# Masked copies handed to other engines, the shared expert's products moved a stage ahead, and a new order of the value products, in a twelve-block network on eight cores

## The chip, the cores and the metric

The kernel runs as one program on the 8 cores of one Trainium2 chip. Each core has its own TensorE (PE), VectorE (DVE), ScalarE (ACT), GpSimd (POOL) and SyncE (SP), its own on-chip memory SBUF and its accumulation memory PSUM, here used as eight banks of 128 partitions by 512 fp32. The input holds 32 sequences of 256 tokens with 128 features; each core takes four of them, 1024 tokens, and needs nothing of the others. The metric is the device time of the slowest core, in microseconds.

## The reference

The network adds twelve sublayers to the residual x, each on the layer norm of x (attention in full, each feed-forward by half):

```python
x = x + 0.5 * L0_ffn(ln(x)); x = x + L0_attn(ln(x)); x = x + 0.5 * L0_ffn(ln(x))
x = x + 0.5 * L1_ffn(ln(x)); x = x + L1_attn(ln(x)); x = x + 0.5 * L1_ffn(ln(x))
x = x + 0.5 * L2_ffn(ln(x)); x = x + L2_attn(ln(x)); x = x + 0.5 * L2_ffn(ln(x))
x = x + 0.5 * L3_ffn(ln(x)); x = x + L3_attn(ln(x)); x = x + 0.5 * L3_ffn(ln(x))
```

Four of them are touched here:

- L1_ffn: each token chooses the one of 8 experts with the largest score (argmax); y = x + x @ expert_w[chosen].
- L2_ffn: shared = silu(x @ Sg) * (x @ Su) @ Sd for every token, and 16 routed experts, each silu(x @ Wg) * (x @ Wu) @ Wd with hidden size 64; softmax of x @ Wr gives the probabilities, the two largest per token are the weights.
- L2_attn: one head of 128 features, softmax(q k^T / sqrt(128)) v over 256 tokens.
- L3_attn: 16 heads of 8 features; weights = (rotated q . rotated k) / (q . k) with q, k = elu + 1, out = weights v, then an output product.

## The kernel before

On a core x lies in SBUF as 8 tiles of 128 tokens. The feed-forward stages work on 4 tiles (512 tokens) in a turn, so there are two turns; the attentions work batch by batch (NB = 4). The program runs in stages: 5 is the second L1_ffn, 6 the first L2_ffn, 7 the attention of L2 (`att2`), 10 holds the second L2_ffn, the first L3_ffn and the attention of L3 (`att3`), 11 the last feed-forward. Each stage is a block with a hand-written instruction list for every engine. Engines signal each other by semaphores, and all of them meet in a barrier at the end of a block (L185 in the rows). Within an engine the written order is the order of execution; nothing is rearranged. So that a stage can open with work in hand, its predecessor runs its beginning in its own tail: norm of the first 4 tiles, their transposes (L402), the routing scores (L524) and, for L2_ffn, the whole routing. That is the object `side`: `shift` (L531, L533), exponentials on ACT (L537), `first` (L542 to L913), `second` (L552 to L558) and `split` (L566 to L576), the last four of them on DVE in some 26 short steps of 128x64.

**Stage 5 (`ffn1`).** For each turn PE makes for each of 8 experts the product of the 4 tiles with its weight (L872, four matmuls, one bank; 7 banks in rotation). DVE copies each under the mask of the choice into a buffer `kept` (L785, the masked copy, in order of the experts) and adds `kept` to x (L791). A product waits for the copy that frees its bank. In the last turn, `side` steps stand between the copies, one after each expert. DVE holds the norm's xn (L349) after the copy of expert 0, PE the transposes L402 after product 2.

**Stage 6 and the L2_ffn in stage 10.** There are 9 items in a turn: item 0 is the shared expert (both matrices in `sgu`, 128 columns of hidden), the other 8 are pairs of routed experts. An item is a pair of matmuls of 512 columns for gate and up (L1055, L1056 in stage 6, L2231, L2232 in stage 10), tanh on ACT (L1011, L2161), products on DVE (L954, L956; L2070, L2072), for the routed ones a weight per token that `pick` spreads (L1052, L2226) from `wT`, a multiplication on POOL (L999, L2129), and the down product. PE begins the stage by turning the weights (L582); DVE casts them to `wT` (L587), and a `pick` waits for that.

**Stage 7 (`att2`).** In each batch's turn DVE takes row maxima of the scores (L1213), ACT the exponentials (L1275), PE transposes them (L1335) and makes the output (L1345), and DVE adds it to x (L1221). In turn NB - 2 it also takes the norm statistics for the next stage (L327 and after), behind the maxima of the last batch. POOL then makes 1/sigma (L364), DVE xn, PE L402.

**Stage 10's `att3`.** Heads go in pairs. For a pair, PE makes denominators and numerators (L2025), ACT inverts, DVE makes a correction `miss` (L2292) and the weights `w` (L2303), POOL for three heads of four the second term `w_fix` = miss * w (L2346); for the fourth DVE makes the corrected `w` itself (L2310). `values` then sums over two blocks of keys, for both heads of the pair, w^T v (L2438) and w_fix^T v (L2441) into `o_b`. Each matmul is 32 columns wide, so that the pair's two heads fill different groups of 32 output rows. Before, the order is block by block: head 0's w and w_fix, head 1's w and w_fix. There are 32 pairs in the stage.

## Time and profile before

| | us |
|---|---|
| median of 3 runs | 762.03 |
| lowest and highest | 761.91, 762.71 |
| profiled execution | 762.58 |
| its span (core 4, the slowest) | 760.8 |
| spans of the other cores | 751.8 to 758.1 |

| engine, core 4 | busy us | share |
|---|---|---|
| PE | 648.7 | 85% |
| DVE | 463.4 | 61% |
| ACT | 312.9 | 41% |
| POOL | 218.1 | 29% |

A timeline row gives the start in us from the start of the core's span, the duration from the first to the last of the grouped instructions, engine and line, what is written from what, the count, and in brackets the idle time of the engine before it with the engine and line that ended it. An fp32 matmul is two records in PE's rows (x4 transposes apart). The granted clock (PEclk) is TensorE's, as a share of 2.4 GHz.

### The profile page before, as it was taken

To read this page: it belongs to the slowest core of one execution; us is meant where nothing else is said; L and a number is where in the kernel's file an instruction comes from. 1 tells how busy PE (TensorE), PEld (TensorE's weight loads), DVE (VectorE), ACT (ScalarE), POOL (GpSimd) and SP (SyncE) were. 2 spreads that over 40 slices of the span, in tenths; PEclk is the share of its full clock that TensorE was granted. 3 is DMA by queue.
4 is the path that set the end of the run, shared out by engine and by line. 5 is a ranking of instruction groups with operands and counts; after the bars stand their busy time and mean duration, and the time that the engine had idled before them with its cause. 6 is when DMAs were issued, how large, how long until landed. Compare 5 with 4: busy or idle time off the path is not lost. (4 is left out here: it accounts for less than half of the span.)

```text
span 760.8 us, 16488 instructions; the slowest of 8 cores (751.8 to 760.8 us)
## 1 busy us (share of the span) xinstructions
PE 648.7 (85%) x6744; PEld 443.9 (58%) x6744; DVE 463.4 (61%) x1087; ACT 312.9 (41%) x652; POOL 218.1 (29%) x194
## 2 busy tenths in 40 slices
PE   3899999877789898988886998669898779888887
PEld 2676776666477676766773556535455435444444
DVE  5676666648243535444376863557755588797955
ACT  1366656433335352533101322413223467566531
POOL 2223070001020201011001342113313568787550
PEclk9899999878999999999878999969998879899999
DMA  6600000010000000000000000000000324332100
GB/s 202 227 2 3 1 3 2 1 42 1 1 3 1 3 2 3 2 3 3 2 1 0 1 1 0 1 0 1 1 1 0 103 85 130 96 109 87 60 2 28
DMA packets 16235, 23.07 MB, mean 30 GB/s; under 512 B 1776, under 2 KB 12400, under 8 KB 16032
## 3 DMA queue, kind: packets, MB, share of 16 engines
q1 hardware_dynamic: 14320, 21.11, 8.9%
q8 instruction: 53, 0.87, 0.5%
q10 hardware_dynamic: 1840, 0.92, 0.4%
q14 instruction: 22, 0.18, 0.1%
HBM read 18.35 MB, written 3.67 MB: 29 GB/s over the span
## 5 line engine op out<-in xcount | busy, mean ns | idle before, releaser
L2346 POOL TENSOR_TENSOR att_w_fix<-att_miss,att_w 128x512 f32<-128x512 f32 x48 | 65.7, 1382 | 29.1 <-DVE att_w L2303 29.1
L1613 ACT ACTIVATE att_prob<-bank,att_low 128x256 f32<-128x256 f32 x128 | 50.2, 475 | 14.6 <-DVE att_low L1463 11.8
L2612 POOL TENSOR_TENSOR att_moved<-att_masked,att_low 128x408 f32<-128x408 f32 x16 | 13.9, 868 | 141.3 <-DVE att_low L2563 141.3
L1463 DVE TENSOR_REDUCE att_low<-bank 128x4 f32<-128x1024 f32 x32 | 39.1, 1223 | 23.9 <-PE bank L1704 23.8
L2025 PE MATMUL bank<-att_q_rows,att_k_rows 72*128 72x256 bf16 x256 | 40.2, 289 | 15.8 <-DVE att_miss L2292 9.7
L2438 PE MATMUL bank<-att_w,att_v 128*32 128x256 f32 x256 | 47.2, 408 | 2.1 <-POOL att_w_fix L2346 1.3
L2025 PEld LDWEIGHTS bank<-att_q_rows,att_k_rows 72*128 72x128 bf16 x256 | 22.3, 101 | 37.3 <-DVE att_miss L2292 13.8
L1698 PE MATMUL bank<-att_k,att_q_heads 64*64 64x256 f32 x512 | 40.2, 389 | 1.4 <-DVE att_q_steps L1421 0.7
L1992 ACT ACTIVATE att_inv<-bank 128x512 f32<-128x512 f32 x64 | 34.8, 598 | 14.2 <-PE bank L2025 14.2
L2441 PE MATMUL bank<-att_w_fix,att_v 128*32 128x256 f32 x192 | 40.3, 390 | 0.0
L2746 PE MATMUL bank<-mix,prob_spread 128*102 128x128 f32 x256 | 33.1, 284 | 7.9 <-DVE prob_spread L2583 7.5
L872 PE MATMUL bank<-wt,ffn_xT 128*128 128x128 f32 x256 | 36.9, 312 | 3.3 <-PEq L185 3.3
L2161 ACT ACTIVATE att_th<-bank 128x512 f32<-128x512 f32 x24 | 14.3, 597 | 58.6 <-PE bank L2232 58.6
L872 PEld LDWEIGHTS bank<-wt,ffn_xT 128*128 128x128 f32 x256 | 35.9, 227 | 3.8 <-issue 3.8
L2555 DVE COPY att_v<-bank 102x512 f32<-102x512 f32 x16 | 11.1, 692 | 44.0 <-PE bank L2723 44.0
L1996 ACT ACTIVATE att_inv<-att_inv 128x512 f32<-128x512 f32 x64 | 37.0, 636 | 0.0
L1718 PE MATMUL bank<-const,att_prob 128*128 128x128 f32 x256 | 36.0, 284 | 1.0 <-DVE att_probT L1457 1.0
L2070 DVE SCALAR_TENSOR_TENSOR att_hid<-att_th,bank 128x512 f32<-128x512 f32 x24 | 16.4, 684 | 32.1 <-ACT att_th L2161 32.1
L2746 PEld LDWEIGHTS bank<-mix,prob_spread 128*102 128x102 f32 x256 | 30.3, 175 | 9.4 <-DVE prob_spread L2583 8.3
L2666 ACT COPY att_mixed<-bank 102x512 f32<-102x512 f32 x32 | 18.8, 586 | 41.2 <-PE bank L2746 37.6
L2292 DVE SCALAR_TENSOR_TENSOR att_miss<-bank,att_inv 128x512 f32<-128x512 f32 x48 | 31.3, 678 | 5.2 <-ACT att_inv L1996 5.2
L2735 PE MATMUL bank<-att_k,q_spread 128*32 128x51 f32 x2048 | 29.2, 210 | 5.4 <-issue 2.7
(407 smaller groups left out, 1514.8 us busy)
## 6 DMA issues: line engine op xcount, KB each, us to landing
att_q_rows<-parts_dram SPq DMA_DIRECT2D x48, 96.0 KB
att_k_rows<-parts_dram SPq DMA_DIRECT2D x48, 96.0 KB
parts_dram<-att_parts SPq DMA_DIRECT2D x7, 384.0 KB, 2.8
wqkv<-in_L_attn_w_qkv_dram SPq DMA_DIRECT2D x1, 1536.0 KB, 10.3
const<-in_const_dram SPq DMA_DIRECT2D x1, 588.0 KB, 4.0
wd<-in_L_ffn_Wd_dram SPq DMA_DIRECT2D x1, 576.0 KB, 8.6
ffn_raw_int<-in_ffn_w_dram SPq DMA_DIRECT2D x1, 576.0 KB, 4.3
x_all<-in_L_attn_x_dram ACTq DMA_DIRECT2D x2, 256.0 KB, 4.5
```

What stands on the lines that cost most here:

```text
L872: last = pe.matmul(y_b[n % BANKS][:, k * P:(k + 1) * P], xT[:, t, k * P:(k + 1) * P], g["wt"][:, WE1 + e, :], start=True, stop=True)
L1463: dve.tensor_reduce(low[:, u % 2, :], unit_b[u % 2].rearrange("p half two c -> p (half two) c"), AX.X, ALU.max, negate=True).then_inc(low_ ...
L1613: last = act.activation(prob[:, u % 2, two, half, :], unit_b[u % 2][:, half, two, :], ACT.Exp, bias=low[:, u % 2, 2 * half + two:2 * half ...
L1698: pe.matmul(unit_b[u % 2][cols, half, two, :], q_heads[rows, t % 2, 4 * u + 2 * two + m, :, :].rearrange("p h i -> p (h i)"), k[rows, t % ...
L1718: last = pe.transpose(flip_b[two][:, (2 * j + half) * P:(2 * j + half + 1) * P], prob[:, u % 2, two, half, j * P:(j + 1) * P], c("ident"))
L1992: act.activation(inv[:, n % 4, :], den_b[n % DEN][:, :], ACT.Ln).then_inc(logged.sem, 1)
L1996: act.activation(inv[:, n % 4, :], inv[:, n % 4, :], ACT.Exp, scale=-1.0).then_inc(inverted.sem, 1)
L2025: last = pe.matmul(banks[e][:, j * S:(j + 1) * S], k_rows[:, kind, 2 * p + e, j * P:(j + 1) * P], q_rows[:, kind, 2 * p + e, :], start=Tru ...
L2346: pool.tensor_tensor(flat(w_fix[:, place % 4]), miss[:, n % 4, :], flat(w[:, n % 6]), ALU.mult).then_inc(w_pool.sem, 1)
L2438: last = pe.matmul(o_b[32 * grp:32 * grp + 32, 0:S], v[:, t % 2, j, at:at + 32], w[:, (2 * n + e) % 6, j, :], start=(m == 0 and j == 0), s ...
L2441: last = pe.matmul(o_b[32 * grp:32 * grp + 32, 0:S], v[:, t % 2, j, at:at + 32], w_fix[:, by_pool(2 * n + e) % 4, j, :], start=False, stop ...
L2746: last = pe.matmul(mix_b[half][0:BK, (u % 4) * P:(u % 4 + 1) * P], prob[:, u * BK:(u + 1) * BK], g["mix"][:, :, :].rearrange("p g i -> p ( ...
```

## The change

It has four parts.

A. In both `ffn1` stages the banks rotate in another order. In stage 5's last turn the masked copies of experts 5 to 7 are no longer made: ACT copies those three products from PSUM to a buffer `lent`, each scaled by the token's 0 or 1 of `chosen` (four activations per expert), and POOL adds `kept` and then the three parts of `lent` to x, having cleared `kept` before. DVE makes xn first, then copies 0 to 3, `shift`, copy 4, `first`, `second` with `split`, and is done. PE makes the products 0 to 6 in a row, then the transposes, product 7, the scores.

B. The shared expert's pair of the first turn is made by PE at the end of the stage before (`shared_pair`, banks 2 and 5), in stage 5 and in `att2`; stages 6 and 10 begin with the routed pair. Their two up banks swap places.

C. In `att2` the scores use banks 6 and 7, and in turn NB - 2 the statistics stand ahead of the last batch's maxima.

D. In `values`, all w products of the pair come first, the two heads by turns, then all w_fix products; the wait for POOL stands ahead of the first w_fix product.

```diff
+def shared_pair(pe, g, half):
+    pe.matmul(g["bank"][2][:, :], g["sgu2"][:, 0, :], g["ffn_xT"][:, half, :], start=True, stop=True)
+    return pe.matmul(g["bank"][5][:, :], g["sgu2"][:, 1, :], g["ffn_xT"][:, half, :], start=True, stop=True)
...
+EXPERT_BANKS = (3, 4, 5, 2, 6, 7, 1)
...
+        LENT = (5, 6, 7) if side is not None else ()
+        if LENT:
+            lent = sb(pre + "lent", [P, len(LENT), N, P])
+            kept_clear, weighed, summed = Signal(nc, pre + "kept_clear"), Signal(nc, pre + "weighed"), Signal(nc, pre + "summed")
...
-        misc, y_b = g["bank"][0], g["bank"][1:1 + BANKS]
...
                         norm_stats(dve, g, ln, None)
                         way.route(dve, use(t), t)
+                        if LENT:
+                            norm_apply(dve, g, ln, None)
+                            dve.wait_ge(kept_clear.sem, 1)
+                            for e in range(LENT[0]):
+                                keep(t, e)
+                                if e == 3:
+                                    side.vector(dve, 4)
+                            side.vector(dve, 5)
+                            side.vector(dve, 6)
+                            return
...
-                            if side is not None:
-                                side.vector(dve, e)
...
+                if LENT:
+                    pool.memset(kept[:, (turns - 1) % 2, :, :], 0.0).then_inc(kept_clear.sem, 1)
...
+                    x = x_tiles(g, turns - 1, N)
+                    pool.wait_ge(y_kept.sem, y_kept.at(turns - 1, LENT[0]))
+                    pool.tensor_tensor(x, x, kept[:, (turns - 1) % 2, :, :], ALU.add).then_inc(summed.sem, 1)
+                    for n in range(len(LENT)):
+                        pool.wait_ge(weighed.sem, n + 1)
+                        pool.wait_ge(summed.sem, n + 1)
+                        pool.tensor_tensor(x, x, lent[:, n, :, :], ALU.add).then_inc(summed.sem, 1)
...
+                def weigh(act, t, n):
+                    e = LENT[n]
+                    at = t * E + e
+                    act.wait_ge(y_ps.sem, at + 1)
+                    for k in range(N):
+                        last = act.activation(lent[:, n, k, :], y_b[at % BANKS][:, k * P:(k + 1) * P], ACT.Copy, scale=g["chosen"][:, t, k, e:e + 1])
+                    last.then_inc(weighed.sem, 1)
...
-                        for e in range(E):
-                            side.scalar(act, e)
+                        side.scalar(act, 2)
+                        weigh(act, t, 0)
+                        side.scalar(act, 4)
+                        weigh(act, t, 1)
+                        weigh(act, t, 2)
...
-                            side.tensor(pe, ln, e)
+                            if e == 6:
+                                side.tensor(pe, ln, 2)
+                            if e == 7:
+                                side.tensor(pe, ln, 3)
...
+                    pe.wait_ge(y_kept.sem, y_kept.at(1, 3))
+                    shared_pair(pe, g, 0)
...
-        gb, ub, cb = g["bank"][2:4], g["bank"][4:6], g["bank"][6:8]
+        gb, ub, cb = g["bank"][2:4], (g["bank"][5], g["bank"][4]), g["bank"][6:8]
...
-                    act.wait_ge(pair_ps.sem, n + 1)
+                    if n >= 1:
+                        act.wait_ge(pair_ps.sem, n)
...
-                    pair(n)
+                    if n >= 1:
+                        pair(n)
...
-        score_b = g["bank"][5:7]
+        score_b = g["bank"][6:8]
...
                     dve.reciprocal(inv[:, t % 2, :], total[:, t % 2, :]).then_inc(s["inverted"].sem, 1)
+                    if t == NB - 2:
+                        norm_stats(dve, g, ln, None)
                     if nxt is not None:
                         maxima(nxt)
-                    if t == NB - 2:
-                        norm_stats(dve, g, ln, None)
...
                 each_turn(pe, NB, turn)
+                shared_pair(pe, g, 0)
...
                 def values(t, p):
                     n = t * PAIRS + p
+                    pe.wait_ge(roughed.sem, 2 * n + 2)
                     pe.wait_ge(w_dve.sem, n // 2 + 1)
-                    pe.wait_ge(w_pool.sem, by_pool(2 * n + 2))
                     if p == 0:
                         pe.wait_ge(s["v_ready"].sem, s["v_ready"].at(t, 1))
                         if t >= 1:
                             pe.wait_ge(s["oT_ready"].sem, s["oT_ready"].at(t - 1, 1))
-                    for j in range(N):
-                        for e in range(2):
-                            grp, m = head(p, e)
-                            at = grp * MEMBERS * VCOL + 32 * m
-                            last = pe.matmul(o_b[32 * grp:32 * grp + 32, 0:S], v[:, t % 2, j, at:at + 32], w[:, (2 * n + e) % 6, j, :],
-                                             start=(m == 0 and j == 0), stop=(m == MEMBERS - 1 and j == N - 1 and not in_two(2 * n + e)))
-                            if in_two(2 * n + e):
-                                last = pe.matmul(o_b[32 * grp:32 * grp + 32, 0:S], v[:, t % 2, j, at:at + 32], w_fix[:, by_pool(2 * n + e) % 4, j, :],
-                                                 start=False, stop=(m == MEMBERS - 1 and j == N - 1))
+                    for term in range(2):
+                        for j in range(N):
+                            for e in range(2):
+                                if term == 1 and not in_two(2 * n + e):
+                                    continue
+                                if term == 1 and j == 0 and e == (0 if in_two(2 * n) else 1):
+                                    pe.wait_ge(w_pool.sem, by_pool(2 * n + 2))
+                                grp, m = head(p, e)
+                                at = grp * MEMBERS * VCOL + 32 * m
+                                src = w_fix[:, by_pool(2 * n + e) % 4, j, :] if term == 1 else w[:, (2 * n + e) % 6, j, :]
+                                last = pe.matmul(o_b[32 * grp:32 * grp + 32, 0:S], v[:, t % 2, j, at:at + 32], src,
+                                                 start=(m == 0 and j == 0 and term == 0),
+                                                 stop=(m == MEMBERS - 1 and j == N - 1 and (term == 1 or not in_two(2 * n + e))))
                     last.then_inc(w_used.sem, 1)
```

What this does to the instructions' order. PE, last turn of stage 5 and the opening of stage 6, before (L872 is an expert's product, L402 the transposes, L524 the scores):

```order
L872 MATMUL bank<-wt,ffn_xT 128x128 x24
L402 MATMUL bank<-const,xn 128x128 x4
L872 MATMUL bank<-wt,ffn_xT 128x128 x4
L524 MATMUL bank<-wr,ffn_xT 128x16 x4
L872 MATMUL bank<-wt,ffn_xT 128x128 x16
...
L582 MATMUL bank<-const,parts 128x128 x4
L1055 MATMUL bank<-ffn_xT,sgu 128x512
L1056 MATMUL bank<-ffn_xT,sgu 128x512
L1052 MATMUL bank<-wT,pick 128x512
L1055 MATMUL bank<-ffn_xT,wg 128x512
```

After (the product is now L769, the transposes L404, the scores L533):

```order
L769 MATMUL bank<-wt,ffn_xT 128x128 x40
L404 MATMUL bank<-const,xn 128x128 x4
L769 MATMUL bank<-wt,ffn_xT 128x128 x4
L533 MATMUL bank<-wr,ffn_xT 128x16 x4
L509 MATMUL bank<-ffn_xT,sgu 128x512
L510 MATMUL bank<-ffn_xT,sgu 128x512
...
L591 MATMUL bank<-const,parts 128x128 x4
L1119 MATMUL bank<-wT,pick 128x512
L1122 MATMUL bank<-ffn_xT,wg 128x512
```

Four products (16 matmuls) moved from behind the scores and transposes to ahead of them, and the two `sgu` matmuls from behind L582 (now L591) into the stage before.

DVE, last turn of stage 5, before:

```order
L785 COPY_PREDICATED ffn_5_kept<-chosen,bank 128x512
L349 SCALAR_TENSOR_TENSOR xn<-x_all,ffn_5_next_mean,ffn_5_next_rstd 128x128 x4
L785 COPY_PREDICATED ffn_5_kept<-chosen,bank 128x512 x4
L531 TENSOR_REDUCE ffn_5_open_top<-bank 128x4
L533 TENSOR_TENSOR ffn_5_open_rest<-bank,ffn_5_open_top 128x64
L785 COPY_PREDICATED ffn_5_kept<-chosen,bank 128x512
```

After, with the line numbers of the changed file:

```order
L351 SCALAR_TENSOR_TENSOR xn<-x_all,ffn_5_next_mean,ffn_5_next_rstd 128x128 x4
L814 COPY_PREDICATED ffn_5_kept<-chosen,bank 128x512 x4
L540 TENSOR_REDUCE ffn_5_open_top<-bank 128x4
L542 TENSOR_TENSOR ffn_5_open_rest<-bank,ffn_5_open_top 128x64
L814 COPY_PREDICATED ffn_5_kept<-chosen,bank 128x512
```

Xn moved ahead of the copies, and one masked copy the fewer stands before `shift`'s first step; the two copies that stood further on, and the add, are gone. POOL in the changed stage 5:

```order
L366 TENSOR_TENSOR ffn_5_rstd<-ffn_5_var,power 128x4
L877 MEMSET ffn_5_kept 128x512
L366 TENSOR_TENSOR ffn_5_next_rstd<-ffn_5_next_var,power 128x4
L883 TENSOR_TENSOR x_all<-x_all,ffn_5_kept 128x512
L887 TENSOR_TENSOR x_all<-x_all,ffn_5_lent 128x512 x3
```

The memset and the four adds are new there.

PE, the last pairs of a batch in `att3`, before (L2438 is w, L2441 is w_fix):

```order
L2025 MATMUL bank<-att_10_q_rows,att_10_k_rows 128x256 x4
L374 MATMUL bank<-const,xn 128x128 x2
L2025 MATMUL bank<-att_10_q_rows,att_10_k_rows 128x256 x4
L2438 MATMUL bank<-att_10_w,att_10_v 32x256
L2441 MATMUL bank<-att_10_w_fix,att_10_v 32x256
L2438 MATMUL bank<-att_10_w,att_10_v 32x256
L2441 MATMUL bank<-att_10_w_fix,att_10_v 32x256
L2438 MATMUL bank<-att_10_w,att_10_v 32x256
L2441 MATMUL bank<-att_10_w_fix,att_10_v 32x256
L2438 MATMUL bank<-att_10_w,att_10_v 32x256
L2441 MATMUL bank<-att_10_w_fix,att_10_v 32x256
```

After:

```order
L2095 MATMUL bank<-att_10_q_rows,att_10_k_rows 128x256 x4
L376 MATMUL bank<-const,xn 128x128 x2
L2095 MATMUL bank<-att_10_q_rows,att_10_k_rows 128x256 x4
L2518 MATMUL bank<-att_10_w,att_10_v 32x256 x4
L2518 MATMUL bank<-att_10_w_fix,att_10_v 32x256 x4
```

The same eight matmuls (two passes each) stand in two rows, w first and w_fix behind.

## Rows read from the trace of the kernel before

**Rows 1.** The spans of the cores: core, us from first to last instruction, mean granted clock.

```profile
core 4: 760.8 us, clock 0.925
```

**Rows 2.** Timeline, core 4, end of stage 5: start us, us, engine, line, operation, [idle before].

```profile
387.90 1.26 PE L402 MATMUL bank<-const,xn 128*128 128x128 f32 x4 [2.80 <-DVE xn L349]
...
392.22 6.33 PE L872 MATMUL bank<-wt,ffn_xT 128*128 128x128 f32 x32
394.32 0.73 DVE L785 COPY_PREDICATED ffn_kept<-chosen,bank 128x512 f32<-128x512 int32 x1 [2.69 <-PE bank L872]
...
403.23 0.69 DVE L791 TENSOR_TENSOR x_all<-ffn_kept,x_all 128x512 f32<-128x512 f32 x1
...
404.82 1.09 PE L582 MATMUL bank<-const,parts 128*128 128x128 f32 x4 [6.26 <-PEq L185]
```

**Rows 3.** Timeline, core 7, the same stretch.

```profile
388.68 1.12 PE L402 MATMUL bank<-const,xn 128*128 128x128 f32 x4 [2.80 <-DVE xn L349]
389.32 2.39 DVE L785 COPY_PREDICATED ffn_kept<-chosen,bank 128x512 f32<-128x512 int32 x3
...
391.38 3.82 PE L872 MATMUL bank<-wt,ffn_xT 128*128 128x128 f32 x32
...
394.19 0.21 DVE L542 TENSOR_REDUCE ffn_open_total<-ffn_open_key 128x4 f32<-128x64 f32 x1
...
399.91 0.23 DVE L576 TENSOR_TENSOR parts<-ffn_open_left,ffn_open_rounded 128x64 f32<-128x64 f32 x1
...
402.38 1.08 PE L582 MATMUL bank<-const,parts 128*128 128x128 f32 x4 [7.18 <-PEq L185]
```

**Rows 4.** Windows, core 4: from:to, us, busy PE PEld DVE ACT POOL, PEclk.

```profile
390.00:394.00 4.00, 4.00 (x21) 4.00 (x20) 0.83 (x2) 0.00 (x0) 0.00 (x0) 0.50 0.00 0
...
407.00:408.00 1.00, 1.00 (x2) 0.34 (x1) 0.00 (x0) 0.00 (x0) 0.00 (x0) 0.63 0.00 0
408.00:409.00 1.00, 1.00 (x4) 0.24 (x3) 0.00 (x0) 0.36 (x1) 0.00 (x0) 1.00 0.00 0
```

**Rows 5.** Instructions of line L546, and POOL's add beside the second (timeline).

```profile
L546 DVE TENSOR_TENSOR ffn_open_prob<-ffn_open_key,ffn_open_total x1: 224/224/224, 397.1 to 397.1; 128x64 f32<-128x64 f32 x1
L546 DVE TENSOR_TENSOR ffn_prob<-ffn_key,ffn_total x1: 1049/1049/1049, 424.6 to 424.6; 128x64 f32<-128x64 f32 x1
...
424.35 1.26 POOL L999 TENSOR_TENSOR ffn_hid<-ffn_hid,ffn_share 128x512 f32<-128x512 f32 x1 [2.66 <-DVE ffn_hid L956]
```

**Rows 6.** Costliest groups of the page: an activation on 256 columns.

```profile
L1613 ACT ACTIVATE att_prob<-bank,att_low 128x256 f32<-128x256 f32 x128 | 50.2, 475 | 14.6 <-DVE att_low L1463 11.8
```

**Rows 7.** Timeline, core 4, the opening of stage 6.

```profile
405.70 1.92 PE L1055 MATMUL bank<-ffn_xT,sgu 128*128 128x512 f32 x2
405.94 0.68 DVE L587 CAST wT<-bank 48x512 bf16<-48x512 f32 x1 [2.02 <-PE bank L582]
...
408.53 0.39 PE L1052 MATMUL bank<-wT,pick 48*128 48x512 bf16 x1
...
410.87 0.60 ACT L1011 ACTIVATE ffn_th<-bank 128x512 f32<-128x512 f32 x1 [1.64 <-PE bank L1056]
```

**Rows 8.** Timeline, core 4, the opening of stage 10.

```profile
513.26 0.60 ACT L2161 ACTIVATE att_th<-bank 128x512 f32<-128x512 f32 x1 [1.64 <-PE bank L2232]
```

**Rows 9.** Timeline, core 4, the tail of attention 2 (stage 7).

```profile
491.11 0.69 DVE L1213 TENSOR_REDUCE att_low<-bank 128x2 f32<-128x512 f32 x1 [0.18 <-PE bank L1319]
...
491.71 0.86 DVE L327 BATCH_NORM_STATS2 att_next_stats<-x_all 128x6 f32<-128x128 f32 x4
```

**Rows 10.** Timeline, core 4, attention 3's value products, and their group on the page.

```profile
672.24 0.63 PE L2438 MATMUL bank<-att_w,att_v 128*32 128x256 f32 x4
...
672.70 0.61 PE L2441 MATMUL bank<-att_w_fix,att_v 128*32 128x256 f32 x4
...
733.13 0.63 PE L2438 MATMUL bank<-att_w,att_v 128*32 128x256 f32 x4 [1.31 <-POOL att_w_fix L2346]
...
L2438 PE MATMUL bank<-att_w,att_v 128*32 128x256 f32 x256 | 47.2, 408 | 2.1 <-POOL att_w_fix L2346 1.3
```

29 lines of the change are left out of this document (21 added, 8 removed).

## The prediction, made before the changed kernel ran

> **What bounds the kernel now.** Read the spans of the cores first [rows 1]. Core 4 is the slowest with 760.8 us; the execution took 762.58 us, so 1.8 us lie around its span, and the median of the runs is 762.03 us, 0.55 us less. The cores share nothing after the start, so the slowest one sets the time. Every stage ends in a barrier of all engines, so a stage is worth what its last engine is worth. The change touches five places, and I read each from the timeline around it.
>
> At the end of stage 5 the last engine is DVE: it ends with the masked copy of expert 7 and the add (L791 at 403.23 + 0.69 = 403.92 us), and PE opens stage 6 at 404.82 [rows 2]. Ahead of that, cores differ. Core 7 comes from its transposes L402 (388.68) to stage 6 (L582, 402.38) in 13.7 us, core 4 in 16.9 (387.90 to 404.82) [rows 2, 3]. The granted clock tells why: in 390:394 core 4 has 0.50, which is 1.2 of 2.4 GHz [rows 4]. Its last four products took 6.33 us where core 7's took 3.82, and DVE waited 2.69 us for one of them. PE had stood idle 2.80 us before L402 on both cores, so the fall is a matter of the core and the execution. On core 7 DVE waits for hardly anything and its own work is the bound.
>
> **Part A, lent copies (stage 5, last turn).** It takes three masked copies (keep 5 to 7) and the add L791 from the end of DVE's work; they go to ACT (12 copies from PSUM with a scale) and POOL (one memset, four adds of 128x512). PE no longer holds four products back for DVE. I build the new tail on core 7's clock times. The norm's xn now comes first, at 387.7, done 388.8. Keeps 0 to 3 follow at 2.39/3 = 0.80 us each [rows 3], to 392.0. PE sets its products in one row: each is 3.82/4 = 0.955 us, and the four more that now stand ahead of L402 move L402 to about 388.9. Then transposes 1.1, product 7 0.96 and logits 1.0 end at 392.0. DVE shifts to 392.5 and keeps expert 4 to 393.2. Then comes the routing: in before it runs from L542 at 394.19 to L576's end at 400.13, 5.94 us with one masked copy among it (about 0.7), so 5.3 us. Undisturbed, DVE would end at 398.5 in place of 401.5 on core 7: -3.0 us there, and a further 3.2 on a core whose clock fell, since fewer products stand behind the idle time: -6.
>
> But POOL adds now lie exactly beside that routing. Four of them at 1.26 us (POOL L999 has the same shape and two inputs) run from 393.3 to 398.4. The trace shows what such an add does to a small DVE step: L546 takes 224 ns when POOL is idle and 1049 ns beside POOL's L999, from 424.65 until 425.70, that is until the add (424.35 + 1.26 = 425.61) is over [rows 5]. A step with two inputs in SBUF waits out the add. Of the routing's steps every second or third is such a one, so each add costs about 0.83 (1.049 - 0.224) to 1.05 us: four cost 3.3 to 4.2; I take 3.6. DVE ends near 402.1 on core 7: +0.6. On core 4, 0.8 us earlier all along and with its 3.2 us of slow clock gone, 401.3 in place of 403.9: -2.6. ACT is no bound: an activation on 256 columns takes 475 ns [rows 6], one of 128 perhaps 0.41, so three sets of four end by 397.7 even at full price, before the last add needs them. If the products still ran into the low clock nothing of the 3.2 would go. Which core is slowest changes, and half the cores show no fall here; I take **-1.5 us**, between -6.0 (clean on core 4) and +1.3 (core 7, stall 4.2).
>
> The Trainium skill, page "SBUF — State Buffer", section "SBUF: two separate sides", says that DVE and GpSimd share one pair of ports as an exclusive lock, held for a whole instruction while the other blocks. The rows of L546 agree. Taken to its limit, DVE would be shut out for the whole of four adds, 4 x 1.26 = 5.0 us, where I count 3.6, and the term would be near zero; reductions, which read one input, should still pass.
>
> **Part B, the shared expert's pair.** Stage 6 opens with L582 (404.82), then two matmuls of 512 columns for the shared gate and up, at half clock 1.92 us each, and only then pick and the first expert's pair: ACT's second tanh starts at 410.87 and had waited 1.64 us for it [rows 7]. The shared pair now runs in the tail of stage 5, where PE is idle for 6.3 us, at no cost. The routed pair then waits only for wT (DVE L587, 405.94 + 0.68 = 406.62), in place of 408.53. That is 1.9 us earlier at most. Against it: the clock came back only after some work, 0.63 in 407:408 and 1.00 from 408 [rows 4]. With less work on PE ahead of it the routed pair itself runs at half clock: 2 x 1.92 in place of 2 x 1.05, so 1.7 of the 1.9 could go again. Bounds -1.9 to +0.4; I take **-0.6**. Stage 10 opens alike (its second tanh, at 513.26, had the same 1.64 us of waiting [rows 8]); there the pair's matmuls, under DVE's tail in attention 2, end within about a microsecond of the stage's start, so PE comes in with a shorter pause: **-0.9**, bounds -2.2 to +0.4.
>
> **Part C, norm before maxima (stage 7).** DVE's norm statistics wait behind L1213, which itself waited 0.18 us for PE; L327 starts at 491.71 and could start at 490.93, where the wait began [rows 9]. The chain norm, POOL rstd, xn, L402 shifts by 0.75 and so does everything to the routing's end. What waits now is the softmax of the last batch (maxima, exp), 1.7 us later; its transposes would be late by that only if PE had nothing to do, and the last x add of DVE stands behind the routing anyway. I take **-0.75**, from -0.9 to +0.5.
>
> **Part D, value products.** Each pair of heads has up to 16 passes (8 matmuls of two), w and w_fix, and four take 0.44 us (672.24 to 672.70 [rows 10], and so on): two column groups already run beside each other, 8 slots of 0.215 us. Alternating by group leaves each group its own 8 passes, so the steady part gives nothing; and PE's idle time before L2438 is 2.1 us in all, of it 1.31 for POOL's last w_fix at 733.13. Now the first term may run before w_fix is there: four of the 8 slots, 0.87 us, slip under that wait. **-0.9**, from 0 to -1.3.
>
> **Sum.** -1.5 - 0.6 - 0.9 - 0.75 - 0.9 = -4.65; on 762.58 that is 757.9 us, on the median of the runs 757.4. Forecast: **757.5 us**.
>
> **Rivals.**
> 1. POOL's adds do not hold DVE, or ACT's late hand-over spreads them so that few steps meet one. For it: reductions and steps from PSUM were not held. Then stage 5 gives 4.0 more, -8.65 in all: 753.4 us. Against it: both rows of L546. Chance 0.15.
> 2. The clock stays low at both openings, as PE idles longer in stage 5's tail (from about 394 to 402, 8 us in place of 6.3). Each opening then costs 0.4 in place of gaining (+0.8 in place of -1.5), and stage 5 gives 1: 762.0 - 1.0 + 0.8 - 1.65 = 760.2. With the opening of stage 10 still gaining, 759. I put it at 759.5.
> 3. Slower: the overlap of the two column groups is lost in the new order of the value products, as groups that take turns pass by pass make PE change columns at every pass. The 32 pairs lie on the path nearly throughout; each extra slot of 0.215 us in a pair costs 32 x 0.215 = 6.9 us. From one extra slot per pair the whole is slower: 757.5 + 6.9 = 764.4 us. Against it: the order before also changes group, at every second product, and overlaps. Chance 0.05.
> 4. Much faster: strict turns of the two column groups make more passes run beside each other than the order before allows. One slot less in each of 32 pairs is 6.9 us less, 750.6 us. Against it: a pair holds only two groups, and the rows show both already in flight. Chance 0.02. The Trainium skill, page "TensorEngine Tiling (Array Packing)", section "Theoretical Speedup", names up to four times for tiles 32 wide, which would speak for this case.
> 5. The change does not do what it says: fewer copies on DVE but the same end, all other terms as forecast: -3.15 + 0.6, that is 759.5 us. It lies in the range; with the second rival it has 0.20.
>
> **How the numbers follow.** The forecast's own case (755.5 to 760.5 by the bounds of its terms) has 0.58, the first rival 0.15, the second with the fifth 0.20, the third 0.05, the fourth 0.02. The range for 8 in 10 goes from 753.4, the first rival, to 761.3, a little over the full sum of the second. A change of 0.2% (1.5 us) is about what a measurement of this kernel can tell from none: faster is below 760.5, slower above 763.55. Faster are the first and fourth rival (0.17), nearly all of the forecast's case (0.53) and six tenths of the second and fifth (0.12): 0.82. Within 0.2% are 0.12, and slower 0.06, the third rival and 0.01 of the second, where stage 5 gives +1.3 in it.
>
> **What would show it right or wrong.** In stage 5's last turn: DVE steps of the routing at about 1 us beside POOL's adds, some four of them, and none of 2.7 us waiting for PE; stage 6 opening 13 to 14 us after L402's old place on every core. At both openings the first routed pair right after L587, and in the granted clock whether it is at 0.5. In attention 2, L402 0.75 us earlier. In attention 3, PE at 0.44 us for four passes as before, and the wait for POOL of 1.31 us reduced by 0.87. The prediction fails low if steps beside POOL's adds stay at 0.22 us, and high if a group of value passes takes over 0.46 us or the low clock lasts into the second routed pair.

## The result and the profile after

The changed kernel took 753.35, 750.70 and 759.24 us in three executions (a fourth took 800.85 us), the kernel before 762.37 us as the median of four. The ratio is 0.9892 with a 95% interval of 0.9859 to 0.9926, that is 8.2 us faster (5.6 to 10.7). I had forecast 4.65 us: the sign was right, the size was not. By the ratio the time is about 754.1 us, which lies in the stated range near its lower end, 753.4; the middle one of the three executions, 753.35, lies 0.05 us below that end. A second measurement of the same kernel gave 0.9875 (0.9847 to 0.9904). In some executions, the one of 800.85 us among them, cores of one die ran slower at a lower clock, and such cores and executions are left out of every comparison, so that some runs below speak of four or six cores.

The spans of the changed kernel's cores, to be held against [rows 1]:

```profile
core 1: 742.0 us, clock 0.942
...
core 4: 751.5 us, clock 0.932
```

A span mixes all stages, and which core is the slowest is decided in good part before any stage that the change touches: in the kernel before, cores 4, 5 and 7, the three slowest, are 5.0 to 7.5 us behind the others already at the barrier that they reach 155 to 163 us into the execution. So the reading that carries this case is another: the time of each stage on each core, from the first PE instruction after one barrier to the first after the next. Means over the cores, with the lowest and highest, in us:

| | stage 5 | stage 6 | stage 7 | stage 10 | stage 11 |
|---|---|---|---|---|---|
| before, 8 cores | 29.6 (28.3 to 31.5) | 66.2 (65.7 to 66.5) | 37.7 (36.6 to 38.4) | 230.4 (228.1 to 231.3) | 22.4 |
| before again, 6 cores | 30.1 (28.3 to 31.5) | 66.2 (65.7 to 66.5) | 37.7 (36.6 to 38.3) | 230.8 (229.8 to 231.3) | 22.5 |
| after, 8 cores | 28.1 (28.1) | 65.0 (65.0 to 65.1) | 35.5 (34.7 to 35.9) | 227.5 (223.8 to 230.4) | 21.6 |
| after again, 8 cores | 28.1 (28.1) | 65.0 (65.0 to 65.1) | 35.3 (33.3 to 36.2) | 226.5 (224.0 to 229.8) | 21.3 |

All five stages got shorter on the mean of the cores, by 1.5 to 2, 1.2, 2.2 to 2.4, 2.9 to 4.3 and 0.8 to 1.2 us. My terms for them were 1.5, 0.6, 0.75, 1.8 and nothing.

**Stage 5.** Core 4 of the changed kernel, timeline of the last turn (L404 are the transposes, L896 ACT's scaled copies, L883 and L887 POOL's adds, L555 to L585 the routing, L591 the next stage), against [rows 2, 3]:

```profile
388.83 0.60 PE L404 MATMUL bank<-const,xn 128*128 128x128 f32 x4
...
389.95 1.15 ACT L896 ACTIVATE ffn_lent<-bank,chosen 128x128 f32<-128x128 f32 x4
...
392.57 1.26 POOL L883 TENSOR_TENSOR x_all<-x_all,ffn_kept 128x512 f32<-128x512 f32 x1 [5.52 <-DVE ffn_kept L814]
...
392.84 1.08 DVE L555 TENSOR_TENSOR ffn_open_prob<-ffn_open_key,ffn_open_total 128x64 f32<-128x64 f32 x1
...
393.98 4.18 POOL L887 TENSOR_TENSOR x_all<-x_all,ffn_lent 128x512 f32<-128x512 f32 x3
394.20 1.12 DVE L972 TENSOR_TENSOR ffn_open_key<-ffn_open_prob,ffn_open_best 128x64 f32<-128x64 f32 x1
...
395.87 0.91 DVE L978 TENSOR_TENSOR ffn_open_one<-ffn_open_key,ffn_open_best 128x64 f32<-128x64 f32 x1
...
397.33 0.91 DVE L972 TENSOR_TENSOR ffn_open_key<-ffn_open_rest,ffn_open_best 128x64 f32<-128x64 f32 x1
...
400.61 0.23 DVE L585 TENSOR_TENSOR parts<-ffn_open_left,ffn_open_rounded 128x64 f32<-128x64 f32 x1
...
401.76 1.09 PE L591 MATMUL bank<-const,parts 128*128 128x128 f32 x4 [8.78 <-PEq L185]
```

Four routing steps took 1.08, 1.12, 0.91 and 0.91 us, one for each of POOL's four adds; their neighbours take 0.22. That is 4.02 - 4 x 0.22 = 3.1 us held up, where I had put 3.6. PE comes to L404 without a pause, and no core shows the fall of the clock that cost core 4 3.2 us before.

**The openings.** Stage 6 on the same core (L1078 tanh, L1122 and L1123 gate and up of the first routed pair, L329 the norm statistics of the second turn), against [rows 7]:

```profile
401.74 0.60 ACT L1078 ACTIVATE ffn_th<-bank 128x512 f32<-128x512 f32 x1 [7.53 <-PEq L185]
...
404.16 2.07 PE L1122 MATMUL bank<-ffn_xT,wg 128*128 128x512 f32 x2
...
404.80 0.86 DVE L329 BATCH_NORM_STATS2 ffn_stats<-x_all 128x6 f32<-128x128 f32 x4
...
406.03 1.87 PE L1123 MATMUL bank<-ffn_xT,wu 128*128 128x512 f32 x2
...
407.94 0.60 ACT L1078 ACTIVATE ffn_th<-bank 128x512 f32<-128x512 f32 x1 [5.60 <-PE bank L1123]
```

The routed pair runs at half clock (2.07 and 1.87 us), so the second tanh comes 407.94 - 401.76 = 6.18 us into the stage; before it was 410.87 - 404.82 = 6.05. On this core nothing was won there. It was on the five cores of the kernel before that had no fall of the clock in stage 5: their shared pair ran at half clock throughout, and their second tanh came 7.2 to 7.4 us into the stage, as on core 7 (409.82 - 402.38 = 7.44):

```profile
409.82 0.60 ACT L1011 ACTIVATE ffn_th<-bank 128x512 f32<-128x512 f32 x1 [2.31 <-PE bank L1056]
```

On those five the routed pair came 1.0 to 1.2 us earlier. What came earlier on core 4 is DVE's norm: L329 starts 3.04 us into the stage, before it was 5.77 (410.59 less 404.82), as this row of the kernel before shows:

```profile
410.59 0.86 DVE L327 BATCH_NORM_STATS2 ffn_stats<-x_all 128x6 f32<-128x128 f32 x4
```

Behind it hang xn (8.13 us into the stage in place of 8.69 on core 4), the transposes and, in PE's order, every later item: the fourth tanh starts at 12.9 to 13.0 us of the stage in place of 13.5 on the three cores of the kernel before that opened as core 4, and 14.2 on the others. Stage 10 opens alike (against [rows 8]; L591 at 502.59):

```profile
508.35 0.60 ACT L2233 ACTIVATE att_th<-bank 128x512 f32<-128x512 f32 x1 [5.18 <-PE bank L2304]
...
508.78 1.78 PE L2303 MATMUL bank<-ffn_xT,wg 128*128 128x512 f32 x2
```

That is 5.76 us into the stage, before 513.26 - 507.19 = 6.07. The second routed pair's first product, the row below it, still starts at half clock (1.78 us in place of some 1.12); so it does on five of the eight cores.

**Attention 2.** Core 4 of the changed kernel, the tail of stage 7 (L1281 maxima, L533 the scores' product), against [rows 9]:

```profile
487.54 0.87 DVE L329 BATCH_NORM_STATS2 att_next_stats<-x_all 128x6 f32<-128x128 f32 x4
...
489.15 0.69 DVE L1281 TENSOR_REDUCE att_low<-bank 128x2 f32<-128x512 f32 x1
...
490.76 1.11 PE L404 MATMUL bank<-const,xn 128*128 128x128 f32 x4 [0.74 <-DVE xn L351]
...
492.55 1.46 PE L533 MATMUL bank<-wr,ffn_xT 128*128 128x16 f32 x8 [0.68 <-ACT ffn_xT L417]
...
501.42 0.22 DVE L585 TENSOR_TENSOR parts<-att_open_left,att_open_rounded 128x64 f32<-128x64 f32 x1
```

The statistics stand ahead of the maxima. PE's pause before the transposes is 0.74 us, where the kernel before has 1.56:

```profile
494.92 1.12 PE L402 MATMUL bank<-const,xn 128*128 128x128 f32 x4 [1.56 <-DVE xn L349]
```

**Attention 3.** A steady pair's products and the last pair's, against [rows 10]:

```profile
719.49 1.06 PE L2518 MATMUL bank<-att_w,att_v 128*32 128x256 f32 x8
...
720.38 1.03 PE L2518 MATMUL bank<-att_w_fix,att_v 128*32 128x256 f32 x4
...
724.47 0.82 PE L2518 MATMUL bank<-att_w,att_v 128*32 128x256 f32 x6
726.21 1.06 PE L2518 MATMUL bank<-att_w_fix,att_v 128*32 128x256 f32 x8 [0.92 <-POOL att_w_fix L2419]
727.31 0.37 ACT L2459 COPY att_oT<-bank 128x256 f32<-128x256 f32 x1 [6.03 <-PE bank L2518]
```

In the steady pair eight passes take 720.38 - 719.49 = 0.89 us, that is 0.44 for four, as before. In the last pair only w_fix waits for POOL now; its eight passes take 1.06 us, and the copy starts 1.10 us after POOL's last result (727.31 - 726.21). In the kernel before it was 735.09 - 733.13 = 1.96:

```profile
735.09 0.37 ACT L2386 COPY att_oT<-bank 128x256 f32<-128x256 f32 x1 [6.94 <-PE bank L2441]
```

### The profile page after: what moved, and what is told of

It reads as the page before. It is cut to its first block and busy times, and to the rows that moved or that the text cites. A ratio compares the mean times of both kernels' runs of the same rounds, so it can differ in the third digit from the quotient of the medians.

```text
span 751.5 us, 16502 instructions; the slowest of 8 cores (742.0 to 751.5 us)
## 1 busy us (share of the span) xinstructions
PE 642.1 (85%) x6744; PEld 436.4 (58%) x6744; DVE 463.5 (62%) x1083; ACT 315.8 (42%) x664; POOL 223.8 (30%) x199
## 5 line engine op out<-in xcount | busy, mean ns | idle before, releaser
L769 PE MATMUL bank<-wt,ffn_xT 128*128 128x128 f32 x256 | 33.3, 293 | 3.3 <-PEq L185 3.3
L2518 PE MATMUL bank<-att_w,att_v 128*32 128x256 f32 x256 | 35.4, 400 | 0.8 <-ACT att_oT L2459 0.8
L769 PEld LDWEIGHTS bank<-wt,ffn_xT 128*128 128x128 f32 x256 | 32.4, 209 | 3.8 <-issue 3.8
L2518 PE MATMUL bank<-att_w_fix,att_v 128*32 128x256 f32 x192 | 33.8, 385 | 0.9 <-POOL att_w_fix L2419 0.9
L2813 PE MATMUL bank<-att_k,q_spread 128*32 128x51 f32 x2048 | 29.2, 210 | 5.2 <-DVE att_masked L2638 2.7
```

Of the source, the lines that this page charges most:

```text
L769: last = pe.matmul(bank[:, k * P:(k + 1) * P], g["ffn_xT"][:, t, k * P:(k + 1) * P], g["wt"][:, WE1 + e, :], start=True, stop=True)
L2518: last = pe.matmul(o_b[32 * grp:32 * grp + 32, 0:S], v[:, t % 2, j, at:at + 32], src, start=(m == 0 and j == 0 and term == 0), stop=(m == ...
```

## Experiments

### Each part taken back alone

**Part A** (the copies of experts 5 to 7 and the add return to DVE, the products to their old places):

```diff
-        LENT = (5, 6, 7) if side is not None else ()
+        LENT = ()
...
+                            if side is not None:
+                                side.vector(dve, e)
...
-                            if e == 6:
-                                side.tensor(pe, ln, 2)
-                            if e == 7:
-                                side.tensor(pe, ln, 3)
+                            side.tensor(pe, ln, e)
```

> The changed kernel with part A alone taken back: in stage 5's last turn DVE makes all eight masked copies and the add, and the products stand among the transposes as before (the new bank order and the shared pair in the tail stay). Theory 1, part A's worth on an undisturbed core is small (four routing steps held 0.7 to 0.9 us each by POOL's adds give back what the three copies and the add free), and large only where the clock fell: stage 5 lasts 28.3 us on most cores (28.1 with A) and 31.5 where the granted clock falls in 386:399; the whole comes out at +0.2 to +3.4 us against the changed kernel, about 755 to 757. Rival, the lent copies are worth the 3 us that DVE's own work shrinks by on every core: stage 5 lasts over 30.5 us on all cores.

Stage 5: 28.3, 28.3, 29.2, 29.3, 30.9, 31.5, 31.5, 31.5 us, mean 30.1, against 28.1 on every core with A. The other stages: 65.1, 35.6, 229.6. So A's worth on a core whose clock does not fall is 0.2 us, as theory 1 said, and the rest of the mean of 2.0 is the fall of the clock that goes away. That only two cores of eight had no fall, and three an intermediate length, was not expected.

**Part B** (the shared pair back at the openings of stages 6 and 10):

```diff
-                    pe.wait_ge(y_kept.sem, y_kept.at(1, 3))
-                    shared_pair(pe, g, 0)
...
-                    if n >= 1:
-                        act.wait_ge(pair_ps.sem, n)
+                    act.wait_ge(pair_ps.sem, n + 1)
...
-                    if n >= 1:
-                        pair(n)
+                    pair(n)
```

> The changed kernel with part B alone taken back: the shared expert's pair is made at the opening of stages 6 and 10 again. Theory 1, part B's worth comes through DVE and not through PE: the first gate comes 2.7 us earlier, so norm statistics and xn of the second turn come earlier, while the first routed pair, now at half clock, comes at the same time (second tanh at 6.0 to 6.2 us of the stage with and without). Then stage 6 lasts 65.7 to 66.5 us (65.0 with B), stage 10's parts before attention 3 get 0.8 to 1.5 us longer, and the whole is 1.5 to 3 us slower than the changed kernel. Rival, the worth is a clock effect alone, fewer low stretches in stage 10: then stage 6 stays at 65.0 to 65.3 us and only stage 10 differs, by 3.4 us steps of clock. If the prediction's own account held (the routed pair earlier), the second tanh would come 0.6 us later in this kernel than with B.

Four cores can be compared. Stage 6: 65.6 to 66.3, mean 65.9, so B is worth 0.9 us there; the second tanh comes at 6.1, 6.2, 6.9 and 7.5 us of the stage, with B at 6.2. So on two of the four the routed pair is not earlier with B, and the gain there can only come through DVE, whose norm statistics start 5.8 to 6.5 us into the stage without B and 3.04 with it; on the other two the pair is 0.7 and 1.3 us earlier as well. Theory 1 had 6.0 to 6.2 for all. In stage 10 the fourth tanh comes at 14.0 to 14.1 us, with B at 12.1 to 12.6. Stage 10: 230.0 to 230.8 on all four, none of the short lengths.

**Part C** (statistics behind the maxima):

```diff
-                    if t == NB - 2:
-                        norm_stats(dve, g, ln, None)
                     if nxt is not None:
                         maxima(nxt)
+                    if t == NB - 2:
+                        norm_stats(dve, g, ln, None)
```

> The changed kernel with part C alone taken back: in attention 2 the norm statistics stand behind the last batch's maxima again. Theory 1: stage 7 lasts 0.7 to 0.8 us longer than with C (35.5 to 36.3), and the rest of the 2.1 us by which this stage got shorter on the mean of the cores (37.7 to 35.5) is the clock, because in the kernel before five cores had one low stretch more in it. The whole is 0.75 us slower than the changed kernel. Rival: the whole 2.1 us belongs to the order, and stage 7 lasts 37 us or more on the mean.

Stage 7 lasts 36.9 to 37.1 us on all eight cores, mean 37.0, against 35.5 and 35.3 on the mean with C. Theory 1 missed (it allowed 36.3 at most). The length is just the rival's 37, but not all of the 2.1 us are the order's: it is worth 1.5 to 1.7, twice my 0.75. Its timeline (core 4, stage start at 464.88):

```profile
489.45 1.26 PE L404 MATMUL bank<-const,xn 128*128 128x128 f32 x4 [1.56 <-DVE xn L351]
...
491.39 1.89 PE L533 MATMUL bank<-wr,ffn_xT 128*128 128x16 f32 x8 [0.68 <-ACT ffn_xT L417]
...
500.71 0.23 DVE L585 TENSOR_TENSOR parts<-att_open_left,att_open_rounded 128x64 f32<-128x64 f32 x1
```

L404 starts 24.57 us into the stage, with C (start at 466.74) 24.02: 0.55 us is the chain I had priced. The scores' product takes 1.89 us here and 1.46 with C, because more of it lies at low clock, as the windows over L404 and L533 show, first of this kernel, then of the changed one (PEclk is the third number from the end):

```profile
489.40:493.30 3.90, 3.17 (x13) 2.53 (x14) 1.38 (x6) 0.58 (x1) 0.00 (x0) 0.58 0.01 2
```

```profile
490.70:494.00 3.30, 2.56 (x13) 2.00 (x14) 1.38 (x7) 0.78 (x3) 0.00 (x0) 0.86 0.01 2
```

The last routing step ends 36.06 and 34.90 us into the stage. The second half of C's worth, 0.6 us on this core, is thus the clock under PE's part of the same chain, entered later and with a shorter pause ahead of it.

**Part D** (the old order of the value products):

```diff
-                    pe.wait_ge(roughed.sem, 2 * n + 2)
                     pe.wait_ge(w_dve.sem, n // 2 + 1)
+                    pe.wait_ge(w_pool.sem, by_pool(2 * n + 2))
...
-                    for term in range(2):
-                        for j in range(N):
-                            for e in range(2):
+                    for j in range(N):
+                        for e in range(2):
```

> The changed kernel with part D alone taken back: the value products in the old order, with the wait for POOL ahead of all of them. Theory 1: only the last batch's end changes, from 18.60 back to 19.54 us between the third and the fourth output product, and the whole is 0.94 us slower. Rival: the new order makes the steady pairs shorter too (the changed kernel's stage 10 is 2.9 us shorter on the mean of the cores), then the first three batches together get longer by some 2 us and the whole by 3 us.

The time between the third and the fourth batch's output product is 19.54 to 19.55 us on all eight cores, with D 18.58 to 18.62 on every compared core of every kernel that has it: 0.94 us. The two batches ahead of it together take 58.0 or 60.1 us with D and 58.1 to 60.2 without. The steady pairs gain and lose nothing beyond 0.1 us.

The whole times of these four kernels are too few to rank the parts: 757.7 us without A, 758.1 and 760.1 without B, 756.4 and 756.9 without C, 751.6 and 756.2 without D, where the changed kernel has 750.7 to 759.2. The 0.75 and 0.94 us that I had expected on the whole for C and D are not to be seen in them; the stages carry these readings.

**Part B alone**, on top of the kernel before (with the bank orders that it needs; all of A, C and D taken back as above):

> The kernel before with part B alone (and the bank orders that it needs). Theory: part B alone makes stage 6 65.0 to 65.2 us on every undisturbed core (65.7 to 66.5 before) and breaks the fixed length of stage 10: in place of 230 to 231 us on every core, lengths between 225 and 231 appear, with a mean near 228.5 (0.94 more than the changed kernel's, for part D's end). Rival: stage 10's shorter lengths need part A or C; then it stays at 230 to 231 less the 0.7 us that the opening gives, on every core.

On the four cores that can be compared stage 6 lasts 64.9 to 65.2 us (before 66.2), which is B's 1.1 us; stage 7 36.6 to 37.1, which is 0.7 less than before on the mean and was not expected. The granted clock differs there: its mean over stage 7 is 0.85 on all four, in the kernel before 0.81 on the three cores that take 36.6 us and 0.77 or 0.78 on the five that take 38.3. Stage 10 lasts 230.6 to 230.7 us, before 230.4 to 230.8 on the mean. The rival held: B alone does not give the short lengths of stage 10, and not even the 0.7 us of the opening show in it. The means of stage 10 over the compared cores, in us:

| before | B alone | all but B | all but A | all but D | all but C | all four |
|---|---|---|---|---|---|---|
| 230.4, 230.8 | 230.6 | 230.3 | 229.6 | 228.7 | 227.1 | 227.5, 226.5 |

Lengths under 228 us appear in every kernel that has B and two more parts, also without C.

### What POOL's adds cost

No adds at the end of stage 5:

```diff
-                if LENT:
-                    x = x_tiles(g, turns - 1, N)
...
-                        pool.tensor_tensor(x, x, lent[:, n, :, :], ALU.add).then_inc(summed.sem, 1)
```

> The changed kernel without POOL's four adds at the end of stage 5: the last turn's routed output is not added to x, all else stands. Theory, POOL's adds hold up DVE's routing (four steps took 0.91 to 1.12 us where others take 0.22): stage 5 lasts 28.1 - 3.1 = 25.0 us, and every routing step takes 0.2 to 0.25. Rival, the long steps come from something else (exponentials, PSUM reads): stage 5 stays at 28.1.

```profile
392.39 0.22 DVE L555 TENSOR_TENSOR ffn_open_prob<-ffn_open_key,ffn_open_total 128x64 f32<-128x64 f32 x1
...
398.19 1.08 PE L591 MATMUL bank<-const,parts 128*128 128x128 f32 x4 [5.64 <-PEq L185]
```

Stage 5 lasts 25.0 us on all eight cores, 3.1 less, and L555 takes 0.22 us. It is the adds that hold the routing up. The one whole time that can be compared, 753.1 us, is no shorter than the changed kernel's: stage 10 took 228.6 us on the mean of the cores in place of 227.5 and 226.5.

The Trainium skill, page "SBUF — State Buffer", section "SBUF: two separate sides", has DVE and GpSimd share one pair of ports as an exclusive lock, held for a whole instruction. The traces agree for steps with two inputs in SBUF: one such step per add waits until the add is over. Reductions ran beside the adds at 0.22 us, so four adds with 1.26 + 4.18 = 5.4 us of POOL time cost DVE 3.1.

### The sum on PE

PE is idle in this tail. So it sums `kept` and the three lent parts in PSUM by products with the identity, POOL does nothing, and DVE adds the bank to x behind its routing:

```diff
+                            dve.wait_ge(summed.sem, 1)
+                            x = x_tiles(g, t, N)
+                            dve.tensor_tensor(x, g["bank"][6][:, :].rearrange("p (k d) -> p k d", d=P), x, ALU.add)
                             return
...
+                    pe.wait_ge(y_kept.sem, y_kept.at(turns - 1, LENT[0]))
+                    last = (turns - 1) % 2
+                    pe.matmul(g["bank"][6][:, :], g["c"]("ident"), kept[:, last, :, :].rearrange("p k d -> p (k d)"), start=True, stop=False)
+                    for n in range(len(LENT)):
+                        pe.wait_ge(weighed.sem, n + 1)
+                        done = pe.matmul(g["bank"][6][:, :], g["c"]("ident"), lent[:, n, :, :].rearrange("p k d -> p (k d)"), start=False, stop=(n == len(LENT) - 1))
+                    done.then_inc(summed.sem, 1)
```

> The changed kernel with the sum taken from POOL to PE, which is idle in that tail: after the shared pair PE adds kept and the three lent parts in one PSUM bank by four products with the identity, and DVE adds the bank to x after its routing (0.4 to 0.7 us). Theory: DVE is held nowhere, so stage 5 lasts 25.0 + 0.7 = 25.7 us (28.1 before), and as PE ends its work about 3 us before the next stage's first matmul in place of 8.8, the first routed pair of stage 6 may run at full clock, 2.1 us in place of 3.9. The whole is 2.4 to 4 us faster than the changed kernel. Rival: ACT's 12 copies or PE's four products end later than DVE's routing and the stage lasts 27 us or more.

Core 4's timeline (L963 are the lent products, L837 the add; core 4's stage 5 starts at 372.93):

```profile
392.95 2.74 PE L963 MATMUL bank<-ffn_lent,const 128*128 128x512 f32 x6
...
396.90 0.68 DVE L837 TENSOR_TENSOR x_all<-bank,x_all 128x512 f32<-128x512 f32 x1
...
398.50 0.63 PE L591 MATMUL bank<-const,parts 128*128 128x128 f32 x4 [2.81 <-PEq L185]
...
400.22 1.76 PE L1124 MATMUL bank<-ffn_xT,wg 128*128 128x512 f32 x2
```

Stage 5 lasts 25.6 us on every core and stage 6 64.0 to 64.6, so 2.5 and 0.8 less than in the changed kernel. PE's pause fell from 8.78 to 2.81 us and L591 runs at full clock, but the clock still falls under the routed pair (1.76 us). Measured a second time:

> The kernel with the sum on PE once more, since its first rounds were disturbed. Expected as its first profile showed: stage 5 25.6 us, stage 6 64.0 to 64.6, so 3.2 to 3.5 us less than the changed kernel in these two; stage 10 between 224 and 231 as with the changed kernel. Whole: 750 to 752 us where the changed kernel has 753.5, ratio to the kernel before about 0.984 to 0.986. Rival: the clock's place in stage 10 moves against it and eats the gain: ratio 0.988 or more.

Stages 5 and 6 as before (25.6; 63.9 to 64.6). Seven executions lie between 752.1 and 753.6 us and an eighth at 760.4, ratio 0.9882 (0.9842 to 0.9921): the rival held. The changed kernel's lie at 752.5 to 754.2 in its own second measurement. Stage 10 took 228.1 and 228.2 us on the mean of the cores (highest 230.9 and 231.2), the changed kernel 227.5 and 226.5. On core 4 the two profiled executions can be laid side by side: stages 5 and 6 89.8 in place of 93.1, stage 10 230.9 in place of 227.7, spans 751.1 and 751.5. A gain of 3.3 us that is there on every core is given back, on the core that was the slowest in both executions, in a stage that the edit does not touch. This version is not measurably better than the changed kernel.

### Why stage 10 changes its length

Before asking why it got shorter I had to know whether it really had been longer:

> The kernel before, unchanged, for the spread of its stages over the cores. If the long stage 10 belongs to that kernel and not to one execution, its undisturbed cores show 230 to 231 us again, with the low clock at the same two places of the stage (about 68 and 88 us after its start); if it is chance of the execution, some cores show 224 to 227 us as the changed kernel's do.

> The changed kernel, unchanged. Stage 5 lasts 28.1 and stage 6 65.0 us on every undisturbed core, stage 7 35 to 36; stage 10 takes one of several lengths between 224 and 230.5 us, by where the low stretches of clock fall, on the mean near 227.5. If the first profiled execution was a lucky one, the mean is 230 instead.

Both held for stage 10. In the kernel before, 13 of 14 compared cores have 229.7 to 231.4 us (the other 228.1); in the changed one lengths between 223.8 and 230.4 appear. For stage 7 of the changed kernel I had expected 35 to 36 us; it took 33.3 to 36.2. The difference arises at few places. One is 64 to 75 us into the stage, where PE waits twice for xn. The kernel before, core 4, windows there:

```profile
571.20:575.20 4.00, 2.09 (x12) 1.28 (x10) 3.86 (x12) 1.07 (x2) 2.31 (x2) 0.98 0.00 0
575.20:581.20 6.00, 6.00 (x13) 3.05 (x14) 1.78 (x5) 1.33 (x3) 1.26 (x1) 0.50 0.00 0
```

The changed kernel, core 1, the same work:

```profile
559.80:563.80 4.00, 2.06 (x9) 1.04 (x8) 3.93 (x8) 0.97 (x3) 2.02 (x2) 1.00 0.00 0
563.80:569.80 6.00, 6.00 (x29) 3.98 (x29) 1.71 (x3) 3.69 (x9) 2.53 (x2) 1.00 0.00 0
```

PE is busy for the same 2.1 of 4 us in both, and the clock then falls in the one and not in the other. To test that it is the place in time, I shifted the work of the kernel before by one more product, made where PE is busy and the clock full:

```diff
+                    if n == 13:
+                        for again in range(1):
+                            pe.matmul(gate_b[n % 2][:, :], wg, g["ffn_xT"][:, half, :], start=True, stop=True)
                     pe.matmul(gate_b[n % 2][:, :], wg, g["ffn_xT"][:, half, :], start=True, stop=True)
```

> The kernel before with one gate product of item 13 of stage 10 made twice: 1.02 us of PE work added where PE is fully busy and the clock is 1.00, some 17 us ahead of the low stretch at 68 us of the stage; nothing is left out. Theory, the fall of the clock at that place depends on where the stage's pauses lie in time and not on the pauses alone: on all or some undisturbed cores the low stretch at 68 us is missed, and stage 10 lasts 226 to 229 us in spite of the added work. Rival, the fall belongs to the pauses of the code: stage 10 lasts 231.0 to 232.0 us on every core.

With 1.02 us of work more, stage 10 lasts 226.6, 226.8, 227.1 and 227.2 us on the four cores that can be compared: on the mean 3.4 to 3.8 less than the kernel before. Nothing in the code's pauses changed. PE's timeline of the kernel before at that place (core 4):

```profile
573.84 0.33 PE L402 MATMUL bank<-const,xn 128*128 128x128 f32 x1 [0.97 <-DVE xn L349]
575.11 1.06 PE L402 MATMUL bank<-const,xn 128*128 128x128 f32 x3 [0.94 <-DVE xn L349]
...
576.64 2.07 PE L2231 MATMUL bank<-ffn_xT,wg 128*128 128x512 f32 x2
```

and with the extra product (core 0):

```profile
570.06 0.33 PE L402 MATMUL bank<-const,xn 128*128 128x128 f32 x1 [0.97 <-DVE xn L349]
571.33 0.92 PE L402 MATMUL bank<-const,xn 128*128 128x128 f32 x3 [0.94 <-DVE xn L349]
...
572.50 1.13 PE L2234 MATMUL bank<-ffn_xT,wg 128*128 128x512 f32 x2
```

The same two pauses of 0.97 and 0.94 us; behind them a product of 2.07 us at half clock or 1.13 at full. The windows with the extra product:

```profile
566.60:570.60 4.00, 2.82 (x13) 1.57 (x11) 3.83 (x15) 1.07 (x2) 1.78 (x2) 1.00 0.00 0
570.60:576.60 6.00, 5.24 (x22) 3.31 (x23) 3.86 (x7) 1.98 (x4) 1.79 (x2) 1.00 0.00 0
```

The second shift, with `range(2)`:

> The same with the product made three times: 2.04 us added. Theory as for one: a length of 227 to 230 us on all or some cores. Rival: 232 to 233 us on every core.

Stage 10 lasts 230.0 to 230.4 us on all eight cores, 2.04 us of work included: just over the range of 227 to 230 that I had given the theory, and under the rival's 232 to 233. The first part of the low stretch is gone and the second is there, as the windows of core 0 show (its stage 10 starts at 507.10, core 4's of the kernel before at 507.19):

```profile
574.90:578.40 3.50, 1.93 (x6) 0.94 (x7) 3.47 (x7) 0.59 (x1) 1.35 (x2) 1.00 0.00 0
578.40:581.80 3.40, 3.40 (x8) 1.74 (x7) 0.16 (x1) 0.48 (x1) 1.26 (x1) 0.50 0.00 0
```

Between one and two products the length jumps by 3.2 us on the mean where the work grows by 1.02. So the low stretch does not belong to the pauses of the code alone, and that extra work as such keeps it away does not fit either, since more work brought half of it back. The size of the effect is not a steady function of the shift, and my number for two products missed.

The same is seen in stage 11, which no part touches. The kernel before has two lengths there: 21.3 us on cores 0 and 1, 22.8 on the six others. The opening, first of core 4 (22.8), then of core 1 (21.3), both after the same pause of 1.73 us and with the same products:

```profile
738.00:742.00 4.00, 3.98 (x6) 1.81 (x7) 1.94 (x11) 1.87 (x2) 1.02 (x1) 0.61 0.01 4
```

```profile
731.90:735.90 4.00, 3.99 (x10) 1.85 (x11) 2.92 (x13) 2.13 (x3) 1.02 (x1) 1.00 0.01 4
```

The changed kernel comes without the low stretch at this place and takes 21.3 us on every core of its second measurement and on four of the first; so do six of the eight cores with two extra products in stage 10.

## Why the prediction was right, and where it was not

- **Part A** (-1.5, bounds -6.0 and +1.3): -1.5 to -2.0 on the mean of the cores. The steps were right: products in one row, no fall of the clock on any core, one held step per add. The hold was 3.1 us, I had 3.6, so core 7's kind of core gained 0.2 where I had lost 0.6, and core 4 gained 3.4 (31.5 to 28.1) where I had 2.6. That the mean came out at 1.5 was in part luck: it was a choice between two kinds of cores, and how many show the fall differs from one execution to the next. Rival 1 (no hold) is refuted; leaving the adds out gave 3.1 us, where the rival had 4.0.
- **Part B** at stage 6 (-0.6): -0.9 to -1.2. The mechanism named held in part. "The routed pair then waits only for wT" is so, but it then ran at half clock, as my bound said it might. On the three cores that opened as core 4, the core I had read, it came no earlier, and the gain came through the first gate and the norm on DVE, which I had not followed; on the other five the pair came 1.0 to 1.2 us earlier. At stage 10's opening (-0.9) the fourth tanh came 12.1 to 12.6 us into the stage, before 13.5 to 13.8: -1.2 to -1.4 on the mean at that point. The low clock lasted into the second routed pair there on five cores, which I had named as a sign of failing high; the stage gained all the same.
- **Part C** (-0.75): -1.5 to -1.7 with all else in place. The term of the sum had half the size: the chain as priced gave 0.55, and the clock under the chain's PE part gave the rest. The fear that the last softmax would be late did not come true.
- **Part D** (-0.9): -0.94, by the mechanism as described; "the steady part gives nothing" held within 0.1 us. Rivals 3 and 4 (column groups) are refuted in both directions: four passes take what they took. The Trainium skill, page "TensorEngine Tiling (Array Packing)", section "Theoretical Speedup", allows up to four times for tiles 32 wide; in this kernel a pair holds two groups, and the new order made nothing shorter.
- **The sum** missed 3.5 us of 8.2. What failed is the step "a stage is worth what its last engine is worth", taken with clocks as they stood in the trace: it had no term for stretches at low clock in places that the change does not touch. Stage 10 gave 2.9 to 4.3 us where B's opening and D account for about 2.2, stage 11 about 1 us where I had nothing, and stage 7 0.7 us beside C's own. The shift runs show that such a stretch in stage 10 comes or stays away with the same pauses on PE, by 1 us of displacement. Rival 2 had the clock as the danger at the openings; it was low there, and the stages still gained.
- That the range held the result was luck. Its lower end, 753.4, is the price of rival 1, which is refuted; the time came down to it by terms that I had too small or not at all. 754.1 is outside the forecast's own case of 755.5 to 760.5, and that span is not what the bounds of the terms add up to either: they give -12.3 to +2.6, 749.7 to 764.6 us.

What stays open: which combination of the parts moves stage 10 to its short lengths (B alone did not, and without B none appeared on four cores; B with D alone was not run), and what sets where a low stretch falls. The fall was followed at one place of stage 10 and at stage 11's opening; the other low stretches of stage 10 were not.

## What to carry to other kernels

Compare stages on all cores, not spans: the changed kernel's stages 5 and 6 repeat to 0.1 us on every core, and the last batch's time showed D's 0.94 us, while whole times scatter by several microseconds. When work is handed to POOL beside short DVE steps with two SBUF inputs, count one held step per POOL instruction, here 0.7 to 0.9 us each, which ate nearly all that three lent copies and the add had freed; an idle PE did the same sum without it (stage 5 at 25.6 us in place of 28.1), though the whole time did not show it. And price an edit upstream of a stage with PE pauses with an uncertainty of what one stretch at low clock cost here (3.2 us in stage 5, 3.2 between the two shifts in stage 10) in either sign, since it also shifts everything behind it.

## What I had not expected of the hardware

With equal pauses (0.97 and 0.94 us) and nearly equal busy time (2.09 and 2.06 of 4 us) the granted clock falls to half in one kernel and stays full in another; 1.02 us of extra product made a stage 3.4 to 3.8 us shorter on the mean, 2.04 us left it 0.2 to 0.6 shorter. A pause of 2.81 us in place of 8.78 let the next stage's first products (L591) run at full clock, but not the routed pair behind them (1.76 us). ACT's scaled copies of 128x128 from PSUM ran four in 1.15 us, 0.29 each, where I had estimated 0.41.
